# Reordering ScalarE's and VectorE's work, and two loads, around the first tiles of a gathered-weights kernel

## The edit

x of tile 2 is issued ahead of b0's table. ScalarE makes W's block of tile 3, A's hi of tile 1 and ht_hi of tile 0 ahead of b_mid of tile 0, and ht_hi of tile 1 ahead of b_mid of tile 2; A's hi of tile 2 stands ahead of b_mid of tile 1. VectorE makes b_t of tile 0 behind lo of ht of tile 0, and in every tile lo of ht ahead of the sum of x2t two tiles on.

```diff
+            sp.dma_start(x_raw[2][:], x_tiles[2]).then_inc(x_in[2], 16)
             sp.dma_start(b0_all[:].rearrange("p s d -> p (s d)"),
                          biases[:, 0:SLOTS * ROWS].to_broadcast([P, SLOTS * ROWS])).then_inc(b0_in, 16)
-            for t in range(2, XS):
+            for t in range(3, XS):
                 sp.dma_start(x_raw[t][:], x_tiles[t]).then_inc(x_in[t], 16)
...
             first_hi_of_x2t(1)
-            act.wait_ge(lo_rows_done, 1)
-            mid_of_b(0)
+            act.wait_ge(s_done, 1)
+            place_w(3)
             for n in range(PARTS):
                 act.wait_ge(a_in[n], 16)
             hi_of_a(1)
...
             hi_of_ht(0)
+            act.wait_ge(lo_rows_done, 1)
+            mid_of_b(0)
+            hi_of_a(2)
             mid_of_b(1)
             hi_of_x2t(2)
-            act.wait_ge(s_done, 1)
-            place_w(3)
-            hi_of_a(2)
-            for t in range(1, TILES):
+            place_w(4)
+            hi_of_ht(1)
+            mid_of_b(2)
+            hi_of_a(3)
+            hi_of_x2t(3)
+            for t in range(2, TILES):
...
             first_lo_of_x2t(1)
-            parts_of_b(0)
...
             mask_and_turn_h(0)
             lo_of_ht(0)
+            parts_of_b(0)
             sum_x2t(2)
             parts_of_b(1)
             move_out(0)
             for t in range(1, TILES - 1):
                 lo_of_x2t(t + 1)
                 mask_and_turn_h(t)
+                lo_of_ht(t)
                 if t + 2 < TILES:
                     sum_x2t(t + 2)
-                lo_of_ht(t)
                 parts_of_b(t + 1)
```

## What the kernel has to compute

```python
# x: (128, 32, 512)
w = weights[itok_B_0_31]; b = biases[itok_B_0_31]
x = x + einsum('bct,bcd->bdt', x, w) + transpose(b, (0, 2, 1))
A = lora_As[itok_B_0_23]; Bm = lora_Bs[itok_B_0_23]      # (128, 512, 16), (128, 16, 512)
x = x + einsum('bti,oi->bto', x, W) + bias1 + 2.0 * einsum('btr,bro->bto', einsum('bti,bir->btr', x, A), Bm)
```

## Baseline

| what | value |
|---|---|
| median of 3 runs | 164.58 us (164.26 to 165.52) |
| profiled execution, its time | 165.17 us |
| its span | 163.4 us |
| TensorE matmuls busy | 154.2 us (94%) |
| VectorE busy | 123.9 us (76%) |
| ScalarE busy | 98.2 us (60%) |
| GpSimd busy | 116.3 us (71%) |
| granted TensorE clock | 1.0 of full speed |
| b0's table, 512 KB | issued at 8.96 us, lands 8.2 us later |
| x of tiles 2 to 5, 256 KB each | issued from 9.43 us on |
| one b_mid (L313) / one b_t (L446) | 724 ns / 797 ns mean |
| four copies of A's hi (L327), 241 ns each | 0.67 us at 16.34 us |

### Its profile

How to read it: one execution, slowest core, us unless ns; L and a number is a source line. 1 busy time by engine, 2 the same in 40 slices (tenths; PEclk the granted TensorE clock), 3 DMA queues, 4 the chain that set the end, 5 groups by cost and what they waited for, 6 DMA issues and landing times.

```text
span 163.4 us, 4309 instructions
## 1 busy us (share of the span) xinstructions
PE 154.2 (94%) x1162; PEld 150.3 (92%) x1162; DVE 123.9 (76%) x284; ACT 98.2 (60%) x352; POOL 116.3 (71%) x296
## 2 busy tenths in 40 slices
PE   3999587999999999999999999999999999999992
PEld 1689577999999999999999999999999999999991
DVE  3496666977787778887788778887778777878772
ACT  4462577666666676676667676666666667665510
POOL 1780699977787778877787778877778777884400
PEclk9999999999999999999999999999999999999999
DMA  4989775466665555467655555646655455534113
GB/s 118 390 239 356 285 209 163 149 193 193 185 175 149 164 158 160 181 195 195 195 171 160 161 167 149 180 178 195 197 191 186 135 170 133 111 121 126 64 64 128
DMA packets 14252, 28.74 MB, mean 176 GB/s; under 512 B 2450, under 2 KB 2707, under 8 KB 14228
## 3 DMA queue, kind: packets, MB, share of 16 engines
q1 hardware_dynamic: 11378, 19.80, 33.1%
q0 software_dynamic: 2560, 8.39, 22.3%
q10 hardware_dynamic: 290, 0.28, 0.6%
HBM read 20.08 MB, written 8.39 MB: 174 GB/s over the span
## 4 chain that ended last, share of the span: by engine, by line
PE 82%; DMA 7%; POOL 2%; ACT 2%; ACTq 2%; issue 2%; POOLq 0%; DVE 0%; DVEq 0%
PE out_ps L512 67%; PE x2t_ps L512 15%; DMA b_raw<-in_lora_b,b_row_of 7%; ACTq L134 1%; POOL first_b L259 1%; ACT w_cat L327 1%; POOL w_raw L250 1%; ACT b_mid L313 0%; POOL bias L228 0%; POOL w_cat L236 0%; ACT L290 0%; ACTq L286 0%; ACT first_b L305 0%; ACTq L288 0%; DVE out_sb L485 0%
## 5 line engine op out<-in xcount | busy, mean ns | idle before, releaser
L512 PE MATMUL out_ps<-w_cat,x2t_hi 128*128 128x256 f32 (+1 forms) x512 | 81.7, 301 | 0.0
L236 POOL TENSOR_TENSOR w_cat<-a_raw,w_cat 128x64 fp32r<-128x64 f32 x124 | 52.1, 451 | 28.5 <-ACT w_cat L327 28.4
L512 PEld LDWEIGHTS out_ps<-w_cat,x2t_hi 128*128 128x128 f32 x512 | 71.3, 190 | 0.1
L512 PE MATMUL out_ps<-w_cat,x2t_lo 128*128 128x256 f32 (+1 forms) x256 | 44.9, 298 | 0.0
L512 PEld LDWEIGHTS out_ps<-w_cat,x2t_lo 128*128 128x128 f32 x256 | 38.1, 192 | 0.0
L243 POOL DMA_INDIRECT b_raw<-in_lora_b,b_row_of x32 | 33.1, 1036 | 5.3 <-issue 4.7
L512 PE MATMUL x2t_ps<-w_blk,x_raw 128*128 128x128 f32 x256 | 35.0, 281 | 1.7 <-issue 1.7
L512 PEld LDWEIGHTS x2t_ps<-w_blk,x_raw 128*128 128x128 f32 x256 | 32.8, 195 | 2.9 <-issue 2.2
L313 ACT ACTIVATE b_mid<-b_raw,lo_rows 128x512 fp32r<-128x512 f32 x32 | 23.2, 724 | 13.9 <-DVE b_t L446 11.7
L327 ACT CAST w_cat<-a_raw 128x64 fp32r x124 | 21.2, 241 | 15.2 <-PE out_ps L512 14.9
L296 ACT CAST x2t_hi<-x2t 128x512 fp32r<-128x512 f32 x30 | 18.6, 621 | 19.2 <-DVE x2t L424 19.2
(11 more groups left out here) (40 smaller groups left out, 69.8 us busy)
## 6 DMA issues: line engine op xcount, KB each, us to landing
x_raw<-in_x SPq DMA_DIRECT2D x32, 256.0 KB, 3.9
out<-out_sb SPq DMA_DIRECT2D x31, 256.0 KB, 3.6
w_raw<-in_w SPq DMA_DIRECT2D x4, 256.0 KB, 4.6
a_raw<-in_lora_a SPq DMA_DIRECT2D x4, 256.0 KB, 5.6
b_raw<-in_lora_b,b_row_of POOLq DMA_INDIRECT x32, 4.1
b_all<-in_biases SPq DMA_DIRECT2D x1, 512.0 KB, 8.2
s_all<-in_w SPq DMA_DIRECT2D x1, 256.0 KB, 2.9
s_all<-in_w ACTq DMA_DIRECT2D x1, 256.0 KB, 3.7
```

The lines of the kernel that those rows point to most:

```text
L236: last = pool.tensor_tensor(a_place(1, t, j), a_of(slots[j]), a_place(0, t, j).bitcast(fp32), ALU.subtract)
L512: return pe.matmul(out_, left, right, start=start, stop=stop, skip_group_check=True)
```

## A guess before measuring

The prediction took TensorE, busy 94% of the span, to bound the kernel, leaving only its waits at the start to win: 0.9 + 1.5 = 2.4 us, for 162.2 us, range 161.0 to 164.0.

## Timing with the edit

Run time went down by 1.3%.

The changed kernel takes 162.82 us (162.06 to 163.27, 4 runs) and the kernel before, over all its runs beside it, 165.05 us: a ratio of 0.9867, 95% interval 0.9823 to 0.9911, or 2.2 us less. The profiled execution took 162.98 us, its span is 161.2 us, 2.2 us less than before.

A forecast was written before the change was run, and what follows sets the result against it.

The forecast's parts named there:

- VectorE's order in the later tiles: Each later tile: sum of x2t moves behind lo of ht, b_t ends about 0.3 us later; slack takes it, counted nothing.
- the feared slip of 0.1 us a tile: Strongest opposing case: ScalarE's next b_mid and W blocks slip, 30 tiles lose 0.1 us each, 3 us against 2.4: 165.2 us.
- The first wait: TensorE's 1.7 us ahead of tile 2's x2t matmuls, for x queued behind b0's table; swapping them wins 0.9 us.
- The second wait: TensorE's 1.51 us for ht_hi of tile 1, made behind b_mid of tile 2; moved ahead, the wait goes altogether.

## Looking back

### Why the prediction was right in its time and wrong in two terms

The main cause of the 2.2 us is one move on ScalarE: ht_hi of tile 1, with W's block of tile 4, ahead of the b_mid of tile 2, which waits for a gather of B's rows that lands near 22.5 us. That move alone, in the kernel before, took it from 165.05 to 163.15 us (ratio 0.9857, interval 0.9775 to 0.9939); the whole change, run beside it, took 163.18. With ht_hi alone put back behind that b_mid, and W's block left ahead of it, the changed kernel took 163.87 us and not 162.82. That is still 1.2 us below the kernel before, and the rows give this half to W's block: the b_mid started at 22.55 us, in the kernel before at 22.51, but ht_hi came at 24.00 and not at 25.10. No run moves W's block alone.

- **What bounds the kernel.** The prediction said that TensorE does, without waits after the first 26 us, so that only waits at the start can be won. That held: a later tile takes 4.56 us before and after. One loss behind 26 us is not in the list of waits: the kernel before took 4.81 us from tile 2 to tile 3, where lo of ht took 0.95 us (at 29.69).
- **VectorE's order in the later tiles, counted as nothing.** That held. Alone it gave 1.0003 (0.9966 to 1.0040). lo of ht ends earlier, the sum of x2t and b_t later, and b_t still ends as the next move out can begin; the feared slip of 0.1 us a tile, for 165.2 us, did not come.
- **The first wait, "0.9 us of the 1.7 is won".** This is the step that failed. The prediction had x of tile 2 land earlier, ahead of b0's table, and took what the first tile wins by that as won at the end. At its place the forecast was close in the first profile: x was there for matmuls at 16.23 us (16.5 foreseen), b_t of tile 0 ended at 17.74 (18.0), the h-by-B matmuls of tile 0 started at 17.80 (18.0, and 18.96 before). That was in part luck. The last quarter of A, put near 15.5, had landed by about 14.1 (issued near 8.5, landed 5.6 us later at most), and W's block of tile 3, which the prediction left out of the work ahead of b_mid, took 0.90 us from 14.47. In three other profiles with the loads and ScalarE's start as changed, W's block began at 14.92 to 15.15 and those matmuls at 18.43 to 18.53, which wins about half a us there. At the end the first wait was worth nothing that could be measured. With the load order alone the kernel took 165.21 us (1.0031, 0.9991 to 1.0070): the earlier tile 1 waited 0.92 us for W's block of tile 3 and 1.80 us for ht_hi of tile 1, and tile 2 started at 26.22 us as before. With the whole change but the load order the median was 162.80 us and the ratio 0.9905 (0.9858 to 0.9952), against 0.9867 and, measured again, 0.9889 with it; the intervals overlap. Two waits in a row were added as if each were on the path, while in the kernel before the second absorbs the first.
- **The second wait, counted at its 1.5 us.** The mechanism was right and the size too small. With that move alone, tile 2 starts 1.94 us earlier. The row of the wait shows 1.51 us idle, but a stop costs more than its idle time. From the start of the last products ahead of the h-by-B matmuls to those matmuls it took 2.15 us and now takes 0.48, as the next matmuls start before the products' 0.64 us are over: that is 1.67. The h-by-B matmuls up to the next second half took 0.69 and now 0.48, another 0.21. x2t of tile 3 started 0.06 us earlier. At tile 4 the lead is 2.19 us (35.60 to 33.41) and at tile 5 it is 2.01: the extra 0.25 and its loss of 0.18 go with a long lo of ht, which fell in tile 2 before and in tile 4 now, and are no part of this wait. The rows of the kernel before, on both sides of its h-by-B matmuls at 25.54:

```profile
23.39 0.64 PE L512 MATMUL out_ps<-w_cat,x2t_lo 128*128 128x256 f32 x4
...
26.23 1.34 PE L512 MATMUL out_ps<-w_cat,x2t_hi 128*128 128x320 f32 x8
```

- **The sum.** 2.4 us were forecast as 0.9 + 1.5; the runs have it as nearly nothing and about 1.9, for 2.2 measured; the rest lies within the intervals. Two errors of opposite sign made the time come out near 162.2, which is luck.

With the second wait gone, the earlier load could have won something again. Tile 1 started 1.18 us earlier in the changed kernel's first profile than without the load order, but this was lost at lo of ht of tile 1, which took 0.99 us (a step of 5.19), and at ht_hi of tile 2, behind a b_mid that waited until 25.49 us for B's rows (a step of 5.29). In a second execution neither wait was there, but b_t of tile 0 held the matmuls until 18.47 us. So that loss is seen in traces and not shown by a run: a kernel that moved ht_hi of tile 2 early as well took 162.43 us against 163.18 for the changed one beside it, with overlapping intervals, which leaves open whether the load's gain can be kept.

### What to carry to other kernels

An engine that works in one fixed order makes short work wait behind work that waits for a load: look at what stands behind the instruction that a DMA releases, and put ahead of it what needs nothing of that load (here 0.3 us of ht_hi and 0.9 us of W's block, worth 1.9 us). Before adding two waits of one engine, ask what time the second is released at: if its release doesn't depend on the first, the first is worth nothing until the second is gone. And a wait's idle time can be less than it costs, where matmuls that would have followed without a gap also lose their overlap (1.5 us in the row, 1.9 at the next tile).

### What the runs showed of the hardware that was not expected

- **The same loads land at different times.** b0's table took 8.2 us from its issue in the profile before and 6.9 us in the run that only moved ht_hi and W's block, in the same load order; TensorE's wait for x of tile 2 was 1.69 us before, and 0.90, 1.91 and none in three other kernels with the old order of loads. One profile does not show what such a wait is worth.
- **A load ahead of the table lands earlier.** Behind the table x of tile 2 landed 8.6 us after its issue at 9.43; ahead of it, 7.0 us after its issue at 8.97, near 16.0 and not 18.0. The table itself went from 17.2 to 17.5 us. Over the nine profiles x landed at 14.5 to 16.0 us ahead of the table (five) and at 16.8 to 18.1 behind it (four). The Trainium skill, "DMA: Bandwidth & Descriptors", section "Queues, rings and completion order", says that each DMA engine consumes a ring's descriptors in ring order; the traces agree, by about 2 us between these two.
- **One lo of ht in an execution can take three times as long.** VectorE's lo of ht has a median of 0.28 us before and 0.41 in the changed kernel. In six of the nine profiles a single one took 0.89 to 1.38 us, in tile 1, 2, 4 or 5, and that tile's step on TensorE was 0.18 to 0.63 us longer than 4.56; in the other three none was above 0.47. Each of the six ran beside GpSimd's lo of A: the 0.99 us one (at 22.17) while GpSimd worked from 21.86 to 23.01, the 0.95 us one before (at 29.69) beside GpSimd's at 29.33. Over the kernel the mean of lo of ht rose from 313 to 421 ns with the new order, and GpSimd's lo of A fell from 451 to 346 ns; with VectorE's loop order alone they were 404 and 337. The Trainium skill, "SBUF — State Buffer", section "Who interferes with whom", says that a VectorE instruction with two SBUF inputs contends with a GpSimd instruction that reads SBUF; these numbers agree with it, though in the changed kernel's second execution lo of ht took 0.31 us under the same overlap, and no run here isolates it.
